# Perceiver layer: where a chunk's context is squared, split and turned, and when early weights are loaded

## What was changed

On ScalarE the square of the next chunk moves from behind the exponentials of step 0 to the beginning of step 0 (in the first chunk it stays), and the split moves from behind the values of step 2 to the beginning of step 2. On the queue the context's high half is turned ahead of the high half of step 2's probabilities instead of behind it, the raw load of the chunk after the next moves from step 3 to step 5, and the loads of the first three experts' weights (1 MB each) go from steps 0 to 2 of chunk 1 to step 7 of chunks 0, 1 and 2. `Wo` and the bias move to step 7 of chunk 3, the projections of the linear attention to step 7 of chunk 4.

```diff
--- before.py
+++ after.py
@@ -387,23 +387,24 @@
             for i in range(NC):
                 for k in range(HP):
                     t = i * HP + k
+                    if i + 1 < NC and k == 2:
+                        turn_ctx(i + 1, 0)
                     turn_hi(t)
                     if i + 1 < NC and k == 2:
-                        turn_ctx(i + 1, 0)
                         turn_ctx(i + 1, 1)
-                    if i + 2 < NC and k == 3:
+                    turn_lo(t)
+                    if i + 2 < NC and k == 5:
                         sp.dma_start(raw, ctx_chunks[i + 2]).then_inc(raw_loaded, 16)
-                    turn_lo(t)
-                    if i == 0 and k == 5:
+                    if i < PREFETCHED and k == 7:
+                        load_unit(sp, i)
+                    if i == PREFETCHED and k == 7:
                         sp.dma_start(Wo_sb[:, :, :], Wo.rearrange("(j p) d -> p j d", p=P)).then_inc(s_rest, 16)
                         sp.dma_start(b_sb[:, :], b_out.rearrange("(a d) -> a d", a=1)).then_inc(s_rest, 16)
-                    if i == 0 and k == 6:
+                    if i == PREFETCHED + 1 and k == 7:
                         sp.wait_ge(bd_zero, 1)
                         for h in range(H):
                             r = h % 8 * HD
                             sp.dma_start(bd[r:r + HD, h // 8, h % 8 * F:(h % 8 + 1) * F], proj[h]).then_inc(s_rest, 16)
-                    if i == 1 and k < PREFETCHED:
-                        load_unit(sp, k)
 
             sp.wait_ge(s_ready, T_ALL)
             for n in range(EARLY_UNITS, KEY_UNITS):
@@ -551,12 +552,16 @@
             def block_(i, par, first=False, last=False):
                 for k in range(HP):
                     keys = not (last and k >= HP - KEYS_AHEAD)
+                    if k == 0 and not first and not last:
+                        square(i + 1)
+                    if k == 2 and not last:
+                        split_ctx(i + 1)
                     if keys and not (first and k == 0):
                         for half in range(2):
                             take_keys(i, k, half)
                     exps(i, k, par, 0)
                     exps(i, k, par, 1)
-                    if k == 0 and not last:
+                    if k == 0 and first:
                         square(i + 1)
                     if first and k == 0:
                         for n, (half, j) in enumerate(FIRST_VALUES):
@@ -567,8 +572,6 @@
                         for n, (ahead, half, j) in enumerate(VALUES[k]):
                             if not (last and ahead):
                                 take_values(unit_no(i, k, 2 + n), ring_bank(k, 2 + n), half, j)
-                    if k == 2 and not last:
-                        split_ctx(i + 1)
                     if last and k >= HP - KEYS_AHEAD:
                         for n in ((0, 1, 2), (3, 4))[k - HP + KEYS_AHEAD]:
                             act.wait_ge(wT_ps, n + 1)
```

## What the kernel has to compute

```python
x = x + xattn(layernorm(x), ctx)     # 128 x 256 queries, 12544 x 256 context, 16 heads of 64
x = x + linear_attn(layernorm(x))    # 16 heads of 16, 128 features, elu + 1
x = x + moe(layernorm(x))            # top-1 of 16 experts, 256 -> 1024 -> 256, capacity 10

def xattn(x, context):
    q, k, v = x @ Wq, context @ Wk, context @ Wv
    attn = softmax(einsum('bhld,bhrd->bhlr', q, k) * SCALE)
    return einsum('bhlr,bhrd->bhld', attn, v) @ Wo
```

## The kernel as it stood

| what | value |
|---|---|
| time, median of 3 | 1060.27 us (1058.19 to 1064.34) |
| the profiled execution | 1058.11 us, span 1056.4 us |
| TensorE matmul busy | 919.9 us (87%) |
| ScalarE busy | 714.4 us (68%) |
| VectorE busy | 633.1 us (60%) |
| GpSimd busy | 575.6 us (54%) |
| granted TensorE clock, mean | 0.95 |
| DMA queue of the sync engine | 162.45 MB, 75.0% of 16 engines' span |

### One profiled run, no edit

One profiled execution on the slowest core, in us unless ns is written; L12 is line 12 of the kernel. 1 busy time (PEld: TensorE's weight loads), 2 busy tenths in 40 slices (PEclk: granted clock), 3 DMA queues, 4 the chain that ended last, 5 costly groups with the idle time before them and its releaser, 6 DMA issues.

```text
span 1056.4 us, 24449 instructions
## 1 busy us (share of the span) xinstructions
PE 919.9 (87%) x9246; PEld 513.8 (49%) x9246; DVE 633.1 (60%) x1331; ACT 714.4 (68%) x973; POOL 575.6 (54%) x378
## 2 busy tenths in 40 slices
PE   5699979979999899988999989999899999938685
PEld 3255535545555455544555445555455555526332
DVE  6676746757676566664767657666476667514241
ACT  3677848868778596875878768787587877714131
POOL 3185744855658466673766739576485765520000
PEclk9899989999999899998999999999899999958599
DMA  8088995884968759696696948869588687795197
GB/s 269 18 170 171 197 229 99 167 155 78 216 115 184 125 90 198 116 194 105 116 182 106 210 90 154 167 112 203 86 165 152 130 155 134 136 335 218 63 353 249
DMA packets 497374, 169.41 MB, mean 160 GB/s; under 512 B 460881, under 2 KB 492386, under 8 KB 497250
## 3 DMA queue, kind: packets, MB, share of 16 engines
q1 hardware_dynamic: 495890, 162.45, 75.0%
q10 hardware_dynamic: 1360, 5.24, 1.2%
HBM read 51.92 MB, written 0.13 MB: 49 GB/s over the span
## 4 chain that ended last, share of the span: by engine, by line
PE 34%; issue 18%; DMA 13%; POOL 10%; SPq 9%; ACT 8%; DVE 7%; ACTq 0%; DVEq 0%; POOLq 0%
PE pair L938 33%; DMA late_mem<-Pall 10%; POOL Pall L470 9%; ACT late_mem L547 5%; SPq L370 3%; SPq L375 2%; ACT Vall L513 1%; DMA late_mem<-in_L_ffn_w_dram 1%; DVE pair L777 1%; DVE pair L774 1%; SPq L364 1%; DMA bd<-in_L_ffn_w_dram 1%; SPq L395 1%; SPq L348 1%; SPq L404 1%
## 5 line engine op out<-in xcount | busy, mean ns | idle before, releaser
L470 POOL TENSOR_TENSOR Pall<-late_mem,Pall 128x1792 f16<-128x1792 f32 x112 | 401.8, 3588 | 287.7 <-ACT alpha L583 150.7
L938 PE MATMUL pair<-late_mem 128*128 128x448 f16 (+1 forms) x2520 | 533.6, 368 | 10.1 <-DVE late_mem L717 9.9
L938 PEld LDWEIGHTS pair<-late_mem 128*128 128x128 f16 x2520 | 240.1, 99 | 288.9 <-issue 40.4
L728 DVE SCALAR_TENSOR_TENSOR Vall<-pair,Vall 128x512 f16<-128x512 f32 x196 | 129.0, 687 | 208.7 <-ACT Vall L513 208.7
L508 ACT ACTIVATE late_mem<-pair 128x448 f16<-128x448 f32 x222 | 120.8, 544 | 186.9 <-PE pair L938 185.8
L547 ACT ACTIVATE late_mem<-pair,negmax,columns 128x896 f32<-128x896 f32 x224 | 233.3, 1096 | 12.4 <-DVE negmax L782 12.4
L938 PE MATMUL pair<-Vall,late_mem 128*128 128x65 f16 (+1 forms) x4704 | 164.7, 195 | 50.9 <-DMA late_mem<-Pall 38.5
L938 PEld LDWEIGHTS pair<-Vall,late_mem 128*128 128x128 f16 x4704 | 157.9, 99 | 86.1 <-issue 69.3
L581 ACT CAST Pall<-late_mem 128x1792 f16<-128x1792 f32 x112 | 191.3, 1708 | 0.0
L938 PE MATMUL pair<-late_mem,qT 64*128 64x448 f16 x1344 | 154.9, 365 | 35.3 <-issue 21.6
L774 DVE TENSOR_REDUCE pair<-pair 128x1 f32<-128x896 f32 x112 | 123.0, 1098 | 81.9 <-PE pair L938 81.9
(11 more groups left out here) (158 smaller groups left out, 400.4 us busy)
## 6 DMA issues: line engine op xcount, KB each, us to landing
late_mem<-in_L_ffn_w_dram SPq DMA_DIRECT2D x15, 1024.0 KB, 11.1
late_mem<-in_ctx_dram SPq DMA_DIRECT2D x14, 896.0 KB, 6.4
early<-in_L_ffn_w_dram SPq DMA_DIRECT2D x6, 1024.0 KB, 6.8
late_mem<-in_L_ffn_w_dram ACTq DMA_DIRECT2D x5, 1024.0 KB, 10.2
late_mem<-Pall SPq DMA_TRANSPOSE x224, 4.3
Wo_sb<-in_L_ffn_w_dram SPq DMA_DIRECT2D x2, 1024.0 KB, 7.9
bd<-in_L_ffn_w_dram SPq DMA_DIRECT2D x2, 1024.0 KB, 7.8
early<-in_L_xattn_Wk_dram SPq DMA_DIRECT2D x1, 1024.0 KB, 7.8
```

What stands on the lines that cost most here:

```text
L470: pool.tensor_tensor(P_part[b][1], P32[b], P_part[b][0], ALU.subtract).then_inc(plo_ready, 1)
L728: v.scalar_tensor_tensor(value_at(V_lo, half, j, DH), projected(at), KV_SCALE, value_at(V_hi, half, j, DH), ALU.mult, ALU.subtract).then_i ...
L938: return pe.matmul(out_, lhsT, rhs, start=start, stop=stop, skip_group_check=True)
```

## Timing with the edit

The edit cost 3.4% of the run time.

| | before | after |
|---|---|---|
| time, median | 1060.16 us (4 runs, 1058.19 to 1064.34) | 1097.53 us (4 runs, 1095.96 to 1098.25) |
| ratio after to before | | 1.0345, 95% interval 1.0312 to 1.0378 |
| span of the profiled execution | 1056.4 us | 1095.9 us |
| TensorE matmul busy | 919.9 us | 942.8 us |
| granted TensorE clock, mean | 0.95 | 0.922 |

What follows compares the result with a forecast made beforehand. TensorE was taken to set the pace inside a chunk; +4.2 +1.3 -1.9 -0.8 = +2.8 us for each of thirteen chunks, less 5 us once, gave about +30 us: 1088 us expected, range 1066 to 1106 us.

Steps and rivals of the forecast that it cites:

- ScalarE stands from the end of step 1 to the end of the scaling, and TensorE, whose projections have three banks, stands for 4.2 us a chunk.: Step 2: the split awaits GpSimd's scaling, keys come 5.5 us late, the fourth projection lacks a bank; +4.2 us a chunk.
- The clock lost by the stop costs 1.3 us.: Behind TensorE's stop in step 2: the next 24 matmuls run slowly, 6.29 us against 5.03; +1.3 us a chunk.
- The stop hides the 1.9 us of waits for turned probabilities.: TensorE's waits for transposes: 1.9 us a chunk goes, but only once, as stop and queue order remove the same wait.
- The square ahead of the keys gains 0.8 us a chunk.: Step 0 on ScalarE: squaring before the keys ends most of TensorE's wait for step 1's exponentials; -0.8 us a chunk.
- The loads spread over three chunks give 5 us once.: Early weight loads: spreading them over three chunks may gain some 5 us, once for the whole kernel.
- The sum: +2.8 us a chunk for 13 chunks, less 5, about 30 us, 1088 us expected.: Whole kernel: +4.2 +1.3 -1.9 -0.8 us a chunk, +36 us over thirteen, less 5 once; slower by over 0.5%, chance 0.80.
- The strongest way to the other side: ScalarE's wait falls into slack, only removed waits count: 13 times 2.7 us and 5 us, about 1022 us; faster, chance 0.13.

## Looking back

### Why the prediction was right, and where its sum was off

The main cause of the 37.4 us is that ScalarE now comes to the split of the context before GpSimd has scaled it, and TensorE stands for that in 13 chunks, 55.2 us in total, and runs at the lower clock behind each stop. With the split alone put back behind the values of step 2, the changed kernel took 1031.62 us instead of 1097.53; with the whole split one step later, still ahead of the keys but with its input ready, it took 1029.54 us; with the split alone moved in the kernel before it took 1107.88 us against 1063.16. So the move costs 45 to 66 us, and the gain of the rest of the change, 31.5 us by itself, is more than spent. The move costs less in the kernel before because its stops take the place of more waits for turned probabilities there: 22.5 us of them went (38.5 to 16.0), against 10.7 us in the changed kernel (18.6 to 7.9), and one stop fewer was made.

- **ScalarE stands from the end of step 1 to the end of the scaling, and TensorE, whose projections have three banks, stands for 4.2 us a chunk.** Right, to the tenth, in the path as well as in the number: ScalarE waited 55.5 us for the scaling in 13 chunks, TensorE 55.2 us for the low part of the keys, 4.25 us in nearly each, after it had filled the three banks.
- **The clock lost by the stop costs 1.3 us.** Right in kind, too small in size. The 61 matmuls from the fourth projection to the end of the next scores took 6.63 us at a granted clock of 0.56, where before they took 3.70 at 1.00: 2.9 us. The prediction had taken the price of the 24 matmuls that followed a loop's turn, 6.29 against 5.03 us, and left out the 12 scores ahead of them, which in the same place took 2.42 us against 1.31. This is the mis-sized term. Over eight chunks the matmuls were busy for 17.4 us longer, 2.2 us a chunk net. The matmuls behind the loop's turns ran slowly for some 2 us less than before, and the rest of that difference stays open.
- **The stop hides the 1.9 us of waits for turned probabilities.** Right: with the split alone moved and the queue's order as before, those waits fell from 38.5 to 16.0 us over the span. The gain of the queue's new order could then not be had a second time: from the first turn of the loop to the fifth a chunk took 68.2 us in the changed kernel, and 68.1 in the kernel with the split alone moved (544.80 us for eight chunks).
- **The square ahead of the keys gains 0.8 us a chunk.** Right as a move of its own: it gave 1049.28 us against 1063.16, and TensorE's wait for the exponentials went from 13.6 to 3.9 us. The two figures of 68.2 and 68.1 us a chunk show none of it together with the split. Over the eight chunks 7.1 us of waits for the exponentials are gone, but the four stops at the loop's turns are 4.0 us longer in the changed kernel than with the split alone moved (21.5 against 17.5), and the matmuls are busy for 3.0 us longer (488.97 against 485.98). Which part of the change does that was not isolated.
- **The loads spread over three chunks give 5 us once.** Of the right size as far as the runs tell, but not isolated, as no run moved the loads alone. In chunk 1 of the kernel before TensorE stood for 3.23 and 4.62 us for turned probabilities and ran at the lower clock after each (0.58 granted over the 4.1 us behind the first, 0.50 over the 4.7 us behind the second); the changed kernel has neither stop. The first turn of the loop came 0.9 us later than before; with the split alone moved, and the loads as before, it came 7.7 us later. That leaves 6.8 us for the rest of the change. With the split put back the first turn came 8.9 us earlier than before, of which three chunks at the 1.5 us that later chunks gained are 4.6. So 4 to 7 us remain for what only the first three chunks have, an estimate from these marks.
- **The sum: +2.8 us a chunk for 13 chunks, less 5, about 30 us, 1088 us expected.** Too low a chunk, and near in the end partly by luck. Between the first turn and the fifth a chunk took 4.05 us more: 4.25 us of stop, 2.2 of slower matmuls and 0.5 of longer stops at the loop's turns, less 2.1 of waits for turned probabilities and 0.9 of waits for the exponentials. The clock was 0.9 us short in the sum, and the loop's 0.5 was not in it. With 4.05 us in all 13 chunks, and 5 us for the loads, the sum would have given about 1108 us, above the range. Up to the first turn, though, the kernel lost only 0.9 us, where three chunks at 4.05 would be 12.2: beside the loads, stops at the split took the place of waits that were there anyway (with the split alone moved the first three chunks lost 7.7 us, where the later ones lost 4.0 each). Behind the fifth turn it lost 6.2 us. The prediction had counted all 13 chunks alike.
- **The strongest way to the other side was 1022 us: ScalarE's wait falls into slack, as the scaling comes earlier with the square.** It did not: the scaling came no earlier relative to step 2, since VectorE's scale still waits in program order for the values of step 1, and GpSimd started 0.3 us after TensorE's keys both before (442.82 and 442.51 us) and after (454.23 and 453.92). Without the wait the kernel took 1029.54 and 1031.62 us, 8 to 10 us above that figure.

### What to carry to other kernels

Before an instruction is put at the head of an in-order engine's step, lay the end of its input's producer against the time at which the engine arrives there, in the profile; a move of 1.7 us of work cost 5 us a chunk because its input came 4.3 us later, and one step further on, with the input ready, the same place cost nothing that the medians show. When a stop reaches TensorE, add the slow stretch behind it, and count every matmul until the clock is back, not only the longest group; here it was 2.9 us behind a stop of 4.25. Several moves that go in together are best timed apart as well: here all but the split was worth 31.5 us, about 3%, and the split hid that.

### What the runs showed of the hardware that was not expected

TensorE's stop at a turn of the hardware loop was not of one length in these kernels. It was 4.1 to 4.6 us in the kernel before, 4.2 to 4.6 with the square alone moved and 4.0 to 4.7 with the split alone moved, but 5.0 to 5.7 in the changed kernel, 5.2 to 5.9 with the split put back and 5.3 to 6.5 with the split a step later. The last three share the queue's new order, the spread loads, the raw load in step 5 and the square's new place, and the square alone leaves the stop as it was; which of the others does it, and how, was not tried. The section "Instruction fetch mechanics" of the Trainium skill's page "Runtime: NRT & Kernel Launch" says that a taken branch to a target that isn't at hand makes the engine wait for a fetch by DMA. The stops at each turn, 4.0 to 6.5 us, agree with it; no run here shows the fetch itself, or what it shares with the queue's transfers. The first two turns with the split put back:

```profile
226.35 2.42 PE L941 MATMUL pair<-late_mem,qT 64*128 64x448 f16 x12 [5.86 <-issue]
228.71 6.48 PE L941 MATMUL pair<-late_mem 128*128 128x448 f16 x24
351.69 2.42 PE L941 MATMUL pair<-late_mem,qT 64*128 64x448 f16 x12 [5.34 <-issue]
354.05 5.27 PE L941 MATMUL pair<-late_mem 128*128 128x448 f16 x24
```

Stops of about the same length are followed by different slow stretches: 24 matmuls took 6.48 us behind the first and 5.27 us behind the second, where full clock gives 5.03. So the price of one stop can't be read from one turn alone; the stops in step 2 were steadier, 2.74 us for the 6 matmuls behind 12 of the 13, and 1.74 behind one.
